# First experts by dispatched tiles: routing and sending inside the latent attention

## What was changed

The latent attention routes the rows of each finished group of 4 sequences while later sequences are attended: normalises, transposes and routes them, ranks each row within its experts, and sends them to slots in DRAM (the last group is routed there and sent in the next phase). The expert phase computes the table of tiles, adds the biases by gates, and works on 63 tiles; replies are gathered and added. The latent frames are written out one by one (`Timetable`) instead of looped. The slots are cleared during the causal attention. Four weights of the relative attention and a bias, whose SBUF is used by the routing, are loaded in the rotary attention instead of at the start.

```diff
+E0, K0 = 8, 2
+TILES0 = TOKENS * K0 // P + E0 - 1
...
-                M, first = expert_weights(nc, G, ffn, 0)
+                M = first_weights(nc, G, ffn, W1)
...
+                    G["first"] = FirstDispatch(nc, G, layer0, M, W, W1)
                     run_attention(nc, G, CausalAttention, W)
                     run_attention(nc, G, LatentAttention, W)
-                experts(nc, G, M, W1, ahead)
+                    first_experts(nc, G, M, W1, ahead)
...
+class FirstDispatch:
+    Q, SENT, ROOMS = 4, 28, 2
+    GROUPED = ("gnorm", "gpow", "gscale", "gT0", "gT1", "route", "choose1", "rank", "choose2", "choose3")
+    UNTIL = dict.fromkeys(("tag", "gcopy", "gs0", "gs1"), SENT)
...
+    def pool(self, pool, name, b):
...
+            gp.indirect_dma_start(self.G["slots0"][:, :], bass.IndirectOffsetOnAxis(self.slot_of[0:T, b, k:k + 1], 0),
+                                  self.room(b)[:, k, :], None).then_inc(self.sent[b % self.ROOMS], 16)
...
+    def pe(self, pe, name, b, c):
...
+            for i in range(Q):
+                ins = nc.tensor.transpose(bank[:, i * T:(i + 1) * T], self.xn[4 * (g % 2) + i][0:T, f * P:(f + 1) * P],
+                                          phase.const("ident", T)[:, 0:T])
+        elif name == "route":
...
+            for i in range(Q):
+                for f in range(DC):
+                    ins = nc.tensor.matmul(bank[0:T, i * E:(i + 1) * E], self.xT[f][:, i * T:(i + 1) * T], self.M["route"][:, f, :],
+                                           start=(f == 0), stop=(f == DC - 1))
...
 class LatentAttention(Phase):
...
-        self.plan = Flow(4, [("s0", 2), ("s1", 2), ("heads0", 3), ("k0", 1), ("k1", 1), ("s2", 2), ("heads1", 3), ("q0", 1),
...
+        self.plan = Timetable(4, [("s0", 2), ("s1", 2), ("heads0", 3), ("k0", 1), ("k1", 1), ("s2", 2), ("heads1", 3), ("q0", 1),
+                                  ("n0", 2), ("q1", 1), ("n1", 2), ("f0", 2), ("v0", 1), ("f1", 2), ("f2", 2), ("f3", 2),
+                                  ("n2", 2), ("stats", 0), ("gscale", 4), ("s3", 2), ("k2", 1), ("v1", 1), ("gT0", 4), ("k3", 1),
+                                  ("n3", 2), ("gs0", 10), ("v2", 1), ("gT1", 4), ("f4", 2), ("f5", 2), ("again", 0), ("project", 3),
+                                  ("route", 5), ("f6", 2), ("f7", 2), ("scale", 0), ("rank", 6), ("choose2", 6), ("finish", 3),
+                                  ("v3", 1), ("ctx0", 0), ("ctx1", 0), ("lat", 0), ("gstats", 3), ("gnorm", 3), ("gpow", 3),
+                                  ("choose1", 5), ("choose3", 6), ("tag", 9), ("gcopy", 9), ("gs1", 10)],
...
+                              NB=self.NB, turns=2, behind=10, grouped=FirstDispatch.GROUPED, until=FirstDispatch.UNTIL)
...
+        slots, empty = self.G["slots0"], self.G["empty"]
+        for e in range(E0):
+            sp.dma_start(slots[e * REGION:(e + 1) * REGION, :].rearrange("(i p) d -> p i d", p=P),
+                         bc(empty[:, :], 1, REGION // P)).then_inc(self.G["emptied0"], 16)
...
+def first_experts(nc, G, M, W1, ahead):
...
+                sp.dma_start(rows[:, s, :], slots[bass.ds(firsts[s], P), :]).then_inc(loaded[s], 16)
...
+                pool.indirect_dma_start(replies[:, :], bass.IndirectOffsetOnAxis(reply_of[:, j:j + 1], 0),
+                                        rows[:, R + j % R, 0:D], None).then_inc(replied[j % R], 16)
...
+            for j in range(TILES0):
+                if j + 2 < TILES0:
+                    turn(j + 2)
+                if j + 1 < TILES0:
+                    up(j + 1)
+                down(j)
...
+            for i in range(NB // 2):
+                dve.wait_ge(gathered[i % N], 16 * (i // N + 1))
+                view = X[0:T, 2 * i:2 * i + 2, :]
+                chain.link(nc.vector.tensor_tensor(view, view, pairs[0:T, i % N, :, 0:D], ALU.add))
+                nc.vector.tensor_tensor(view, view, pairs[0:T, i % N, :, D:2 * D], ALU.add).then_inc(added, 1)
```

More of the change, by code:

```diff
@@ L1039, in pe @@
                 self.ready(pe, "f7", b)
-                spots = [self.plan.order.index(n) % ring.size for n in ("v3", "f7")]
+                spots = [self.plan.spot_of(n, b)[0] % ring.size for n in ("v3", "f7")]
                 if spots[0] != spots[1]:
@@ L1120, in dve @@
         ctx = self.ctx[par]
-        if name == "stats":
+        if name in FirstDispatch.DVE:
+            self.dispatch.dve(dve, name, b, c, chain)
+        elif name == "stats":
             self.norm_stats(self.norm, X[0:T, b, :], chain)
@@ L1494, in allocate, with sync @@
         self.set_up, self.scored, self.clipped_ready, self.exped = sem("set_up"), sem("scored"), sem("clipped_ready"), sem("exped")
+    def sync(self, sp):
+        late = self.W["late"]
+        for dst, src in late["loads"]:
+            sp.dma_start(dst, src).then_inc(late["loaded"], 16)
+        sp.wait_ge(late["loaded"], 16 * len(late["loads"]))
     def act_start(self, act):
@@ L2401, in run_attention, with first_weights @@
         (stream if isinstance(kind, type) and issubclass(kind, (Streamed, LatentAttention)) else attention)(nc, G, stack, kind(nc, G, W))
-def expert_weights(nc, G, stack, layer):
+def first_weights(nc, G, stack, W1):
     t = G["t"]
[L2408 to L2432, removed]
@@ new lines, in first_weights @@
+    sb, _, sem = G["alloc"](stack, "e0")
+    b2 = W1["pT"][:].rearrange("p c r -> p (c r)")[0:E0, 0:D]
+    M = dict(weights=sb("weights", [P, E0, 2 * D + 1]), route=sb("route", [P, DC, E0]), rb=sb("rb", [P, E0]),
+             b1=sb("b1", [P, E0]), b2=b2)
+    loads = [(M["route"][:], t["L0_ffn_router_w"].rearrange("(c p) e -> p c e", p=P)),
+             (M["rb"][:], t["L0_ffn_router_b"].partition_broadcast(P)), (b2, t["L0_ffn_b2"]),
+             (M["b1"][:], t["b1T"])]
+    loads += [(M["weights"][:, :, c * P:(c + 1) * P], t["L0_ffn_W1"].rearrange("e (c p) f -> c p e f", p=P)[c]) for c in range(DC)]
@@ L2435, in columns @@
+    loads.append((M["weights"][:, :, D:2 * D], t["L0_ffn_W2"].rearrange("e f d -> f e d")))
+    M["everything"] = dict(loads=loads, zero=[], loaded=sem("everything"))
+    return M
 def columns(tile, gain, bias):
@@ L2438, in columns @@
             for i, v in enumerate((gain, bias)) for c in range(DC)]
-def experts(nc, G, M, W1, ahead):
-    layer, E = M["layer"], M["E"]
-    K = (2, 4)[layer]
+def first_experts(nc, G, M, W1, ahead):
     NB, X, const = G["NB"], G["X"], G["const"]
-    SRC = (X, G.get("S2"))[layer]
-    Q = 4
-    NC = NB // Q
-    with ExitStack() as stack:
[L2452 to L2475, removed]
-        block = stack.enter_context(nc.Block())
[L2479 to L2486, removed]
-        def first(c):
-            return isinstance(c, int) and c == 0
-        def last(c):
-            return isinstance(c, int) and c == NC - 1
-        def driver(eng, piece, work, chain=None):
-            for name in order:
-                piece(name, 0, 0)
-            def body(c, par):
-                for e in range(E):
-                    work(c, par, e)
-                    if not last(c):
-                        for name in at.get(e, ()):
-                            piece(name, c + 1, 1 - par)
-            over(eng, NC, body, chain)
@@ new lines, in first_experts @@
+    E, K, Q, R, N = E0, K0, 4, 8, 6
+    there = G["first"]
+    LAST = NB // Q - 1
+    assert there.SENT == LAST * Q
+    slots, replies, spare = G["slots0"], G["replies0"], E * REGION
+    weights, b2, part = M["weights"], M["b2"], there.part
+    with ExitStack() as stack:
+        sb, psum, sem = G["alloc"](stack, "m0")
+        final = sb("final", [P, Q * K, D + 2])
+        rows = sb("rows", [P, 2 * R, D + 2])
+        pairs = sb("pairs", [P, N, 2, K * D])
+        expert = [sb(f"expert{i}", [P, 2 * D + 1]) for i in range(3)]
+        tileT, hidden = [sb(f"tileT{i}", [P, D]) for i in range(2)], [sb(f"hidden{i}", [P, P]) for i in range(2)]
+        gatesT = [sb(f"gatesT{i}", [P, Q * T]) for i in range(2)]
+        reply_of = sb("reply_of", [P, TILES0], mybir.dt.int32)
+        table = sb("table", [P, 2, PADDED0], mybir.dt.int32)
+        small, ones = there.small, there.ones
+        steps, tiles, weight, ends, counts = small[0:E, 0:28], small[0:E, 28:29], small[0:E, 29:30], small[0:E, 30:31], small[0:E, 31:32]
+        passed, place = small[0:E, 32:32 + PADDED0], small[0:1, 96:96 + PADDED0]
+        bank = [psum(f"bank{i}") for i in range(8)]
+        copied, tagged, sent = sem("copied"), sem("tagged"), sem("sent")
+        counted, tiled, ended, listed, placed, tabled = (sem(n) for n in ("counted", "tiled", "ended", "listed", "placed", "tabled"))
+        gates_turned, gates_ready = sem("gates_turned"), sem("gates_ready")
+        bias_ready, bias_added = sem("bias_ready"), sem("bias_added")
+        loaded, replied = [sem(f"loaded{i}") for i in range(R)], [sem(f"replied{i}") for i in range(R)]
+        tile_turned, tile_ready, expert_ready = sem("tile_turned"), sem("tile_ready"), sem("expert_ready")
```

(196 more changed lines are left out.)

428 lines of the change are left out of this document (236 added, 192 removed), and 4 rows, old and new, of the table scale.

## The program it belongs to

```python
def _L0_ffn_ref(x, router_w, router_b, W1, b1, W2, b2):      # D 256, hidden 128, 8 experts, top 2
    routing_weights = jax.nn.softmax(x @ router_w + router_b, axis=-1)
    top_k_weights, top_k_indices = jax.lax.top_k(routing_weights, TOP_K)
    top_k_weights = top_k_weights / jnp.sum(top_k_weights, axis=-1, keepdims=True)
    routing_mask = zeros.at[b_idx, t_idx, top_k_indices].set(top_k_weights)
    h1 = jax.nn.gelu(jnp.einsum('btd,nde->btne', x, W1) + b1, approximate=False)
    out_per_expert = jnp.einsum('btne,nef->btnf', h1, W2) + b2
    return jnp.sum(out_per_expert * routing_mask[..., None], axis=-2)
```

## Baseline

| what | us |
|---|---|
| median of 3 runs | 3329.14 (3320.31 to 3334.44) |
| the profiled execution's own time / its span | 3325.31 / 3323.4 |
| TensorE busy in the span | 2990.8 (90%) |
| VectorE / ScalarE / GpSimd busy | 2356.1 (71%) / 1677.9 (50%) / 838.2 (25%) |
| latent attention's last addition to the residual starts | 1291.34 |
| first experts' first instruction of VectorE | 1293.88 |
| rotary attention's first instruction of VectorE | 1560.83 |
| first experts' bias matmuls, busy | 17.6 |
| mean granted TensorE clock (share of full speed) | 0.949 |

### Profiler output for the unedited kernel

One profiled execution on the slowest core, in us unless ns is written; L12 is line 12 of the kernel. 1 busy time (PEld: TensorE's weight loads), 2 busy tenths in 40 slices (PEclk: granted clock), 3 DMA queues, 4 the chain that ended last, 5 costly groups with the idle time before them and its releaser, 6 DMA issues. The chain is left out here.

```text
span 3323.4 us, 78589 instructions
## 1 busy us (share of the span) xinstructions
PE 2990.8 (90%) x28488; PEld 2114.3 (64%) x28488; DVE 2356.1 (71%) x4873; ACT 1677.9 (50%) x3240; POOL 838.2 (25%) x1093
## 2 busy tenths in 40 slices
PE   7998999999999996999999599999998799993992
PEld 6886565565555654666788366666665677772771
DVE  5997567666666664676888466666664599994887
ACT  3776455555555552332555244444443588782551
POOL 0000344444444441000000100000000124445771
PEclk9998999999999997999999799999998899995996
DMA  7000444444444540000000233332331578775677
GB/s 184 16 0 2 145 150 146 136 135 135 149 147 146 149 143 2 1 0 1 1 0 0 54 68 68 68 68 60 68 68 27 170 216 232 219 226 175 198 205 257
DMA packets 316577, 351.63 MB, mean 106 GB/s; under 512 B 104536, under 2 KB 290016, under 8 KB 316224
## 3 DMA queue, kind: packets, MB, share of 16 engines
q1 hardware_dynamic: 176128, 175.06, 20.0%
q10 hardware_dynamic: 127216, 139.94, 14.2%
q0 software_dynamic: 13008, 33.56, 3.0%
HBM read 109.49 MB, written 207.08 MB: 95 GB/s over the span
## 5 line engine op out<-in xcount | busy, mean ns | idle before, releaser
L1094 ACT ACTIVATE x_probs<-x_held,x_minus_top 112x488 f32<-112x488 f32 x256 | 177.5, 694 | 281.4 <-DVE x_minus_top L1148 281.4
L1876 DVE TENSOR_REDUCE x_top<-x_scores 112x2 f32<-112x750 f32 x256 | 231.0, 934 | 119.0 <-PE x_scores L1733 114.6
L771 POOL TENSOR_TENSOR x_rstd<-x_var,g_minus_half 112x1 f32<-112x1 f32 x128 | 74.1, 579 | 744.6 <-DVE x_var L767 744.6
L970 POOL TENSOR_TENSOR x_probs<-x_probs,x_inverse 112x488 f32<-112x488 f32 x256 | 250.6, 1000 | 10.0
L1009 PE MATMUL x_ring<-w_xkv,x_kv 128*122 128x512 f32 x512 | 242.3, 596 | 1.2 <-PEq L231 1.2
L1002 PE MATMUL x_ring<-x_kv,w_xkv 128*128 128x488 f32 x512 | 234.7, 592 | 1.8 <-ACT x_kv L1069 1.1
L1142 DVE SCALAR_TENSOR_TENSOR x_held<-x_scores,x_keep 112x976 f32<-112x976 f32 x128 | 150.3, 1174 | 109.2 <-PE x_scores L1022 101.0
L965 POOL TENSOR_TENSOR x_inverse<-x_sums,x_minus_one 112x2 f32<-112x2 f32 x128 | 94.6, 739 | 420.2 <-ACT x_probs L1094 420.2
L1842 ACT ACTIVATE x_probsT<-x_scores 125x1792 f32<-125x1792 f32 x96 | 159.8, 1664 | 79.2 <-PE x_scores L1752 79.2
L1733 PE MATMUL x_scores<-x_slots 32*112 32x375 f32 x1024 | 171.5, 538 | 28.0 <-DVE x_top L1876 14.2
L771 POOL TENSOR_TENSOR a_rstd<-a_var,g_minus_half 112x1 f32<-112x1 f32 x64 | 35.6, 556 | 560.8 <-DVE a_var L767 560.8
(11 more groups left out here) (417 smaller groups left out, 7524.9 us busy)
## 6 DMA issues: line engine op xcount, KB each, us to landing
expert_slots<-d_empty ACTq DMA_DIRECT2D x32, 3612.0 KB, 13.4
by_position<-r_by_position SPq DMA_DIRECT2D x64, 784.0 KB
r_bias<-by_position SPq DMA_DIRECT2D x64, 392.0 KB
m_rows<-expert_slots SPq DMA_DIRECT2D x143, 129.0 KB
x_kq_swapped<-x_kq_raw ACTq DMA_DIRECT2D x64, 243.5 KB, 3.5
x_slots<-x_kq SPq DMA_DIRECT2D x512, 30.4 KB
m_rows<-expert_replies SPq DMA_DIRECT2D x32, 448.0 KB, 7.8
w_ctx<-in_ctx SPq DMA_DIRECT2D x32, 375.0 KB
```

The lines of the kernel that those rows point to most:

```text
L970: self.nc.gpsimd.tensor_tensor(probs, probs, self.inverse[0:T, u:u + 1].to_broadcast([T, XK]), ALU.mult).then_inc(self.weighted, 1)
L1094: nc.scalar.activation(self.probs[u % 6][0:T, :], self.held[m % 2][0:T, i, :], ACT.Exp, scale=self.scale, bias=self.minus_top[0:T, m % 2, ...
L1876: nc.vector.tensor_reduce(self.top[0:T, g, 2 * half:2 * half + 2], self.scores[0:T, 1024 * half:1024 * (half + 1)].rearrange("t (a c) -> t ...
```

## Measured

New time over old: 0.9826, so faster.

The changed kernel takes 3270.8 us (3269.57 to 3271.38, 4 runs) against 3328.53 us (3320.31 to 3334.44, 4 runs): ratio 0.9826, 95% interval 0.981 to 0.9842, 57.7 us less. The profiled execution took 3271.38 us, its span is 3269.4.

What follows compares the result with a forecast made beforehand. TensorE was taken to set the pace in the latent attention and first experts. Replacing 269 us of dense experts by 161 saves 108; the latent attention loses about 24 and 14; net 70 less, 3259 us, range 3212 to 3306.

Steps and rivals of the forecast that it cites:

- TensorE sets the latent frames, so the routing's matmuls lengthen them, by 24 us: Latent attention: transposes (9.4 us), router (14.7) and ranks land on the full TensorE and lengthen the stage by about 24 us.
- Sends on GpSimd and claims on the ring of banks cost about 14 us of waits in the frames: Latent frames: two sends per frame of some 0.94 us on GpSimd, and more claims on four banks, about 14 us.
- The latent attention grows by 38 us: Latent attention: about 24 us of routing on TensorE plus about 14 us of waits.
- 63 tiles at the second layer's 1.29 us: 81 us: New expert stage: its tile loop copies the second layer's, 1.29 us per reply, so 63 tiles take an estimated 81 us.
- 31 us from the first send to the first reply: Ahead of the tiles: last sends, table and biases take about 31 us with 8 sends; second layer 55 with 32.
- 161 us for the new stage: New expert stage: routing 17, sends to first reply 31, tiles 81, gathers 24, last replies and barriers 8 us.
- the forecast 24: End of the new expert stage: gathers take about 24 us, half of the second layer's 47.
- The last group's routing, forecast at 17: After the latent attention: routing the last group takes about 17 us, as the chain of vector operations takes now.
- Rival: slower if TensorE waits 4.5 us in each frame: Latent frames: TensorE waits for sends and routing, some 4.5 us in each of 32: 144 against 108, 3365 us; slower 0.07.
- 108 forecast: First experts' stage: the dense 269 us replaced by 161 us, so 108 us saved.

## Afterwards

### Why the prediction was right on direction and size, and off in two terms

The forecast was 3259 us, within 3212 to 3306; measured were 3270.8. The main cause was as forecast: the dense experts, on a full TensorE, took 269.5 us between the latent and the rotary attention, and routing, biases, 63 tiles and gathers take 182.2 us in their place, 87.3 less; the latent attention pays 28.8 us for it. Written-out frames alone, in the kernel before, gave only 6.7 us (ratio 0.998, interval 0.9963 to 0.9996), so they do not explain the gain.

- *TensorE sets the latent frames, so the routing's matmuls lengthen them, by 24 us.* Held: against the kernel before with its frames written out, TensorE's busy time in the latent stage grew by 23.5 us (932.1 to 955.6), and the routing's matmuls take 23.8 us by themselves, 4.6 of them for the ranks. With the transposes and router matmuls issued twice the stage grew by another 20.9 us, but the granted clock fell in the frames as well (0.97 from 500 to 830 us, against 0.99), so that run does not price them.
- *Sends on GpSimd and claims on the ring of banks cost about 14 us of waits in the frames.* The size came near in part by luck: TensorE's idle time in the stage grew by 9.0 us. The sends are worth little of it: with those of 28 sequences left out the stage was 2.5 us shorter. GpSimd, busy 164 of 330 us there, has room. The claims held: from 420 to 1240 us TensorE waits 14.4 us for banks that VectorE has yet to free, where it had no wait before (at the stage's ends it idles 5 us less). What the sends do cost comes later: the first tile came 10.1 us earlier without them and the kernel's median was 6.2 us lower (3259.34 to 3270.9, 4 runs), as the last of them land after the routing is done.
- *The latent attention grows by 38 us.* Measured were 28.8: 23.5 of work and 9.0 of idle time, less the 3.7 that written-out frames took off the stage by themselves, which the sum left out.
- *63 tiles at the second layer's 1.29 us: 81 us.* Held: the replies were sent from 1389.6 to 1469.6 us, 1.29 us each. With plain transfers in place of GpSimd's sends the gathers began 8 us earlier, while ScalarE finished a tile each 1.16 us in place of 1.18, so the sends end last but hardly hold the others up.
- *31 us from the first send to the first reply.* This is the step that failed. It was scaled from the second experts, which have no biases (by 1 us for each of 24 sends fewer, though theirs start 1.45 us apart). Here the first send is at 1347.3 and the first reply at 1388.8, 41.5 us, because TensorE does 64 bias matmuls and 32 gate transposes first, at half clock, and turns to the first tile 25 us after the table is complete (1358.1 to 1383.4). With the biases left out the first tile was transposed at 1362.2 and the kernel took 3250.4 us, 20.4 less. The prediction named the biases and gave them no time.
- *161 us for the new stage.* 182.2 measured: 10 us more up to the first reply; 7.5 us between the end of GpSimd's last send in the attention's block and the next block's first instruction (1338.4 to 1345.9), in which these sends land and for which the sum had no term; and 28 us for the gathers with their additions (1472.1 to 1500.4), where the forecast 24 was scaled from the gathers' issues alone (19.5 here). The last group's routing, forecast at 17, took 18.3 us.
- *Rival: slower if TensorE waits 4.5 us in each frame.* The frames grew by 28.8 / 32 = 0.9 us each.

Together: 87.3 us saved for 108 forecast, 28.8 lost in the frames for 38, and 4.5 lost further on, which is within that stretch's scatter. That is 54.0 us by the two profiled executions and 57.7 by the medians, for 70. The forecast came this close partly because two errors cancel, 21 us too much saved and 9 too much lost, and that is luck.

### What to carry to other kernels

A dispatched tile loop is priced well from another one in the same kernel by its slowest engine's pace; what stands ahead of it is not, unless it does the same work, so list every piece that must end before the first tile. Work that no tile needs (here a bias that could be added at the end) should not stand ahead of the first tile in TensorE's order: leaving it out gave 20.4 us; moving it was not tried. In a stage where one engine is full, an addition to that engine costs its own time (23.5 us here) and some waits for shared buffers (part of the 9.0), and one to another engine little, until the hand-over.

### What the runs showed of the hardware

TensorE's clock stayed at its lower level, 1.2 GHz (0.50), from 1345 to 1383 us although bias matmuls and transposes kept it busy 36.25 of 38 us; these contract over 8 and 112 rows. It was at that level already from 1324 to 1345 us, when the engine was busy 5.79 of 21 us. It was at 2.4 GHz (1.00) from 1390 on, in the tile loop with its 128 rows. The same bias matmul between dense expert matmuls took 374 ns at the median, at full clock, and here 643 ns in the mean; the 64 of them kept TensorE busy 29.7 us here and 17.6 before:

```profile
L2575 PE MATMUL m_ring<-e_b,m_gatesT x64: 374/374/733, 1310.6 to 1530.4; 8*112 8x256 f32 x64
```

```profile
L2777 PE MATMUL m_bank<-w_pT,m_gatesT 8*112 8x256 f32 x64 | 29.7, 643 | 0.9 <-ACT m_gatesT L2844 0.9
```

The first line is the tile m_gatesT of the kernel before, the second a group of the changed kernel from 1300 to 1505 us. The Trainium skill, "TensorE: Matmul & The Clock Gate", section "Part 1: The HAM clock gate", says that the gate follows how busy TensorE has been recently. TensorE's records of busy time do not agree here: they are nearly gapless for 38 us and the clock did not rise. With the routing's transposes and router matmuls issued twice it even fell in a full stream: TensorE was busy without a gap from 545 to 551 us at 1.00, the router matmuls (128 rows, 8 columns) ran back to back from 549.5 to 553.4, and from 552 to 558 us the clock was 0.50 with the engine busy 5.97 of 6 us. What set the clock in the two places no run told apart. With the biases left out the clock was 0.89 in the mean of the tile loop's first 18 us.

GpSimd spends 0.96 us on an indirect send of replies and starts the next, if it is ready, 0.30 us later, where SyncE's plain transfer of as many rows took 0.45 us to issue. The Trainium skill, "DMA: Bandwidth & Descriptors", section "SWDGE vs HWDGE vs iDMA", says that GpSimd's descriptors are computed in software and SyncE's in dedicated hardware, which sets up faster; the two medians, 960 and 447 ns, agree, though the one is indirect and the other plain, which these runs do not separate.
